# A mixture-of-experts block with routing and the shared expert in one stage, and the routed experts in two passes

## The chip, the cores and the metric

The kernel runs on one core of one Trainium2 chip. A core has TensorE (PE, its weight loads PEld), VectorE (DVE), ScalarE (ACT), GpSimd (POOL) and SyncE (SP); each takes its instructions in order, and they meet only through semaphores. The metric is the device time of one execution in microseconds. Before the change three runs took 3161.24, 3173.97 and 3190.70 us: the median is 3173.97 us.

## The reference, cut to what matters

One decoder layer on x of 16 x 512 tokens (8,192) of width 256, in float32. Self-attention and cross-attention come first and are untouched here. Then:

```python
def _swiglu(x, w1, w2, w3):
    return silu(x @ w1) * (x @ w3) @ w2
...
logits = x_flat @ router_w                    # x_flat = layernorm(x), 8 experts
scores = softmax(logits)
_, sel = top_k(scores + expert_bias, 2)
top_scores = take_along_axis(scores, sel, -1)
...
for e in range(E):                            # each token's two experts
    y_e = _swiglu(routed_input, w1[e], w2[e], w3[e])
...
out_experts = einsum('nk,nkd->nd', top_scores, unsorted)
shared_out = _swiglu(x_flat, sw1, sw2, sw3)   # a ninth expert for every token
x = x + (shared_out + out_experts)
```

All widths are 256. Every product is made from three products of a high and a low part of each operand (`hi*hi`, `hi*lo`, `lo*hi`), so a tile's up product is 6 matmuls of 512 columns and its down product 6 of 256.

## The kernel before, in words

`attention` writes its result `x2` to DRAM. `mixture` then runs three stages, each a block of its own that ends when all engines are done.

**Routing (`route`).** Tokens go by groups of 8 tiles of 128 (8 groups). For each group SP loads 1 MB; DVE takes mean and variance (L1279, L1282); POOL makes 1/sqrt (L1220, L1223); DVE writes the normalised rows (L1289); ACT copies them for the second choice (L1249); PE transposes (L1399); ACT copies the result; PE makes the logits (L1405); DVE picks two experts (L1298 to L1327); PE counts places in the experts' regions (L1412 to L1417); DVE turns these into row numbers (L1331 to L1339); POOL scatters the rows to the `regions` tensor in DRAM, 16 indirect DMAs a group (L1228). A row holds 256 values, the choice's score and its destination. In each group ACT and POOL also split one expert's weights into high and low parts (L1243, L1213). The groups hardly overlap: a group's routing starts after its normalisation, which waits for the `rstd` that POOL makes once its scatters for the group before are out. At the end 8 indirect DMAs write padding rows (L1234) and DVE makes the table `where`: the expert and start row of each 128-row tile.

**Routed experts (`swiglu`, names `e_`).** 136 tiles, a software pipeline in which slot s does the last step of tile s-4 and the first of tile s. SP loads a tile's rows from `regions` (L1540). PE transposes them, ACT and DVE split them; PE makes the up product; ACT takes tanh (L1614), DVE makes silu and the gate with two operations (L1656, L1660, with the score); PE transposes, ACT and DVE split; PE makes the down product; ACT copies it to `e_y` (L1625); POOL scatters it to `shares` in DRAM at the row that it read from the tile (L1580, L1586).

**Shared expert (`swiglu`, names `s_`).** 64 tiles through the same steps, with the mean, variance and normalisation made again; POOL adds the two shares and x (L1566, L1569), DVE adds the down product (L1675), SP stores the output.

The order on each engine is fixed by the lists of `(lag, step)` that `run_pipeline` walks: in each slot the steps stand in the list's order.

## Time and profile before

| quantity | value |
|---|---|
| runs | 3161.24, 3173.97, 3190.70 us |
| profiled execution, its time | 3183.62 us |
| its span, first to last instruction | 3181.8 us |
| attention | 0 to 2210.8 us |
| routing | 2210.8 to 2596.0 us |
| routed experts, 136 tiles | 2596.0 to 2982.0 us |
| shared expert, 64 tiles | 2982.0 to 3181.8 us |

The stages' limits are the first instruction of each in the timeline: the first load of `f_x_in`, of `e_rows` and of `s_rows`. Read the table with the busy shares: an engine that is busy most of a stage sets its pace; where none is, the stage is a chain of waits.

### The profile page before, as it was taken

The numbers are of one execution on the slowest core, as the hardware profiler recorded it, in microseconds if no ns is written. First come the engines' busy times: TensorE is split into PE (matmuls) and PEld (weight loads), VectorE is DVE, ScalarE is ACT, GpSimd is POOL, SyncE is SP. The second block draws the span as 40 slices with busy tenths as digits, with TensorE's granted clock in tenths as the row PEclk, the third lists the DMA queues.
The fourth block names the chain that finished last, engine by engine and source line by source line (L and its number), as shares of the span: only waits on it lengthen the run. The fifth ranks groups of instructions, "written<-read, shape, count | busy, mean of one in ns | idle before, by whom it ended". The sixth has DMA issues, their size and how long they took to land. (4 is left out here: it accounts for less than half of the span.)

```text
span 3181.8 us, 52714 instructions
## 1 busy us (share of the span) xinstructions
PE 2316.1 (73%) x13996; PEld 1550.0 (49%) x13997; DVE 1523.7 (48%) x4848; ACT 1009.1 (32%) x2211; POOL 676.6 (21%) x954
## 2 busy tenths in 40 slices
PE   3768878888787787887888878875222139999799
PEld 2435545445454454554544545443222138778677
DVE  4444535445355454454544545433332345555587
ACT  0223333333333333333333233331111114444454
POOL 0000101001011010010100101001444544444587
PEclk8658887787878878788777797886555569999899
DMA  5232242222422323224222242101222223333454
GB/s 112 53 39 55 47 68 61 34 54 47 74 54 34 63 65 47 54 34 81 61 34 54 34 84 58 27 15 34 96 88 88 87 90 97 94 98 95 127 179 149
DMA packets 167597, 219.76 MB, mean 69 GB/s; under 512 B 25472, under 2 KB 114608, under 8 KB 167472
## 3 DMA queue, kind: packets, MB, share of 16 engines
q1 hardware_dynamic: 154416, 182.69, 26.6%
q0 software_dynamic: 13056, 35.81, 3.2%
q14 instruction: 97, 0.79, 0.1%
q8 instruction: 28, 0.46, 0.1%
HBM read 130.12 MB, written 87.18 MB: 68 GB/s over the span
## 5 line engine op out<-in xcount | busy, mean ns | idle before, releaser
L606 ACT ACTIVATE probs<-scores_t 128x512 f32<-128x512 f32 (+1 forms) x896 | 438.2, 534 | 1065.1 <-PE scores_t L873 874.4
L708 DVE CUSTOM_DVE_ANT_0 scratch<-scores,row_mask 128x128 f32<-128x128 f32 (+3 forms) x1024 | 471.1, 488 | 470.3 <-PE scores L857 464.4
L857 PE MATMUL scores<-k_stack,q_stack 50*128 50x128 f32 (+3 forms) x1024 | 329.7, 501 | 212.6 <-DVE row_max L708 131.6
L550 POOL TENSOR_SCALAR rstd<-mean_var 128x4 f32<-128x4 f32 x32 | 7.9, 246 | 1849.3 <-DVE mean_var L677 1849.3
L867 PE MATMUL scores_t<-q_stack,k_stack 52*128 52x512 f32 (+3 forms) x1024 | 234.1, 463 | 148.6 <-DMA q_stack<-max_rows 96.8
L857 PEld LDWEIGHTS scores<-k_stack,q_stack 50*128 50x128 f32 x1024 | 162.8, 235 | 330.9 <-DVE row_max L708 208.7
L884 PE MATMUL outs<-probs,v_ones 128*32 128x512 f32 (+3 forms) x2048 | 240.5, 575 | 0.0
L867 PEld LDWEIGHTS scores_t<-q_stack,k_stack 52*128 52x128 f32 x1024 | 113.1, 212 | 256.8 <-issue 149.5
L1399 PE MATMUL r_turned<-f_eye,rows 128*128 128x128 f32 x128 | 29.1, 421 | 214.0 <-DVE rows L1289 214.0
L1586 POOL DMA_INDIRECT shares<-e_y,e_place x136 | 132.8, 977 | 215.9 <-issue 191.0
L1228 POOL DMA_INDIRECT regions<-rows,slot_no x128 | 124.1, 969 | 65.5 <-issue 38.4
L873 PE MATMUL scores_t<-eye_bf,tri_bf 64*128 64x64 bf16 x2048 | 134.8, 211 | 0.0
L1656 DVE SCALAR_TENSOR_TENSOR e_gated<-e_tanh,e_ups 128x256 f32<-128x256 f32 x136 | 57.3, 421 | 154.3 <-ACT e_tanh L1614 154.3
L1399 PEld LDWEIGHTS r_turned<-f_eye,rows 128*128 128x128 f32 x128 | 26.1, 226 | 214.8 <-DVE rows L1289 190.3
L697 DVE TENSOR_TENSOR feat_lo<-work,feat_hi 128x512 fp32r<-128x512 f32 x128 | 86.3, 690 | 91.5 <-ACT feat_hi L599 91.5
L719 DVE RECIPROCAL o_sum<-work 128x16 f32<-128x16 f32 x128 | 32.9, 257 | 178.3 <-PE work L826 170.3
L795 DVE TENSOR_REDUCE xrow_max<-scores 128x8 f32<-128x512 f32 x128 | 86.2, 685 | 52.7 <-PE scores L963 52.1
L599 ACT CAST feat_hi<-work 128x512 fp32r<-128x512 f32 x128 | 72.7, 588 | 117.5 <-PE work L826 117.3
L1694 PE MATMUL e_ups<-up_hi,e_x_lo 128*128 x272 | 108.5, 399 | 0.0
L1694 PE MATMUL e_ups<-up_lo,e_x_hi 128*128 x272 | 108.5, 399 | 0.0
L1694 PE MATMUL e_ups<-up_hi,e_x_hi 128*128 x272 | 108.3, 398 | 0.0
L884 PEld LDWEIGHTS outs<-probs,v_ones 128*32 128x32 f32 x2048 | 59.1, 128 | 82.6 <-issue 75.1
(279 smaller groups left out, 5484.1 us busy)
## 6 DMA issues: line engine op xcount, KB each, us to landing
stack_dram<-qk SPq DMA_DIRECT2D x64, 512.0 KB, 3.3
q_stack<-stack_dram SPq DMA_DIRECT2D x192, 128.0 KB, 6.7
k_stack<-stack_dram SPq DMA_DIRECT2D x192, 128.0 KB, 7.1
e_rows<-regions SPq DMA_DIRECT2D x136, 129.0 KB, 2.1
s_share<-shares SPq DMA_DIRECT2D x128, 128.0 KB, 2.1
x_in<-in_x SPq DMA_DIRECT2D x16, 512.0 KB, 3.5
x_res<-in_x SPq DMA_DIRECT2D x16, 512.0 KB, 5.2
x<-x_out SPq DMA_DIRECT2D x32, 256.0 KB, 2.3
```

The lines of the kernel that those rows point to most:

```text
L599: ins = act.copy(dst, src)
L606: act.activation(bank_of(probs, it, exp_done, n)[:, 0:width], bank_of(scores_t, it, exp_done, n)[:, 0:width], ACT.Exp).then_inc(exp_done.s ...
L697: ins = dve.tensor_tensor(dst, src, hi.bitcast(F32), ALU.subtract)
L708: dve.tensor_tensor_reduce(out=scratch[:, s, 0:w], in0=scores[s][:, 0:w], in1=row_mask[:, T - w:T], scale=1.0, scalar=LOWEST, op0=ALU.add, ...
L795: dve.tensor_reduce(xrow_max[:, n // 2, HC * (n % 2):HC * (n % 2 + 1)], bank_of(scores, it, scores_ready)[:].rearrange("p (h m) -> p h m", ...
L857: pe.matmul(bank[:, 0:w], q_stack[base:base + MAX_ROW, pair, t * P:(t + 1) * P], k_stack[base:base + MAX_ROW, pair, 0:w], start=True, stop ...
L867: pe.matmul(bank[:, col:col + w], k_stack[rows, pair, kt * P:(kt + 1) * P], q_stack[rows, pair, kt * P:T], start=True, stop=False)
L873: ins = pe.matmul(bank[:, at:at + HALF_ROWS], tri_bf[rows, part, :], eye_bf[rows, rows], start=False, stop=part == 1)
L884: ins = pe.matmul(outs[0][VW * j:VW * (j + 1), kt * P:T], v_ones[:, kt, h, :], tile[:, col:col + w], start=(k == 0), stop=(kt == 2), tile_ ...
L1228: pool.indirect_dma_start(regions, bass.IndirectOffsetOnAxis(slot_no[g % 2][:, j:j + 1], 0), rows[g % 2][:, j // RQ, j % RQ, :], None).the ...
L1586: pool.indirect_dma_start(shares, bass.IndirectOffsetOnAxis(place[r][:, 0:1], 0), y[r][:], None).then_inc(stored[r], 16)
L1694: ins = pe.matmul(bank_part, w, x, start=j == 0, stop=j == len(todo) - 1)
```

## The change

There are now two stages after attention.

**`route_and_share`** does routing and the shared expert together, by slots of one tile. 16 units of 4 tiles go through load, moments, rstd, normalise, transpose, logits, up, silu, hidden, down and output at the slots given by the constants (MOMENTS 3 ... OUTPUT 18 and 20, STORE 20); a group of 8 tiles goes through the routing arithmetic at slots 17 to 21 and its 16 scatters from slot 22 on, two per slot. There are 86 slots. A token's row is normalised once by DVE straight into the row that is scattered (no second copy), with both scores behind it, and goes to two of 16 regions, one set for first and one for second choices. The transposes yield both logits and the shared expert's input. Up products have weights as the stationary operand here, so that the hidden values need no transpose. The result plus x goes to `partial` in DRAM. DVE, no longer POOL, makes the low parts of the weights; silu is one ACT operation; the last expert's weights are split at the end, since their place holds hidden values until then. 16 indirect DMAs write padding rows.

**`experts`** runs 144 tiles: 72 with the first choices, 72 with the second. POOL gathers the tile's 128 rows of `partial` into `base` by an indirect DMA; DVE computes down product times score plus `base`; POOL scatters `base` back, to `partial` in the first pass and to `out` in the second. The second pass's first gather waits for all scatters of the first. ACT takes silu in one operation and DVE gates with one; ACT's copy of the down product is gone.

**POOL, expert stage.** Before (`e_y` down product, `e_place` destination rows, numbers are buffers; a tile u has buffer u mod 8):

```order
L1580 CAST e_place0<-e_rows0 128x1 [waits e_loaded0,e_stored0]
L1586 DMA shares<-e_y5,e_place5 18432x256 [waits e_place_ready,e_y_ready]
L1580 CAST e_place1<-e_rows1 128x1 [waits e_loaded1,e_stored1]
L1586 DMA shares<-e_y6,e_place6 18432x256 [waits e_place_ready,e_y_ready]
L1580 CAST e_place2<-e_rows2 128x1 [waits e_loaded2,e_stored2]
L1586 DMA shares<-e_y7,e_place7 18432x256 [waits e_place_ready,e_y_ready]
```

A tile has one indirect DMA, which waits for its result. Now (`e_base` is gathered from `partial` and scattered back):

```order
L1752 DMA partial<-e_base6,e_place6 10240x256 [waits e_y_ready]
L1745 DMA e_base7<-partial,e_place7 128x256 [waits e_place_ready]
L1736 CAST e_place1<-e_rows1 128x1 [waits e_loaded1,e_stored1]
L1752 DMA partial<-e_base7,e_place7 10240x256 [waits e_y_ready]
L1745 DMA e_base0<-partial,e_place0 128x256 [waits e_place_ready]
L1736 CAST e_place2<-e_rows2 128x1 [waits e_loaded2,e_stored2]
L1752 DMA partial<-e_base0,e_place0 10240x256 [waits e_y_ready]
L1745 DMA e_base1<-partial,e_place1 128x256 [waits e_place_ready]
L1736 CAST e_place3<-e_rows3 128x1 [waits e_loaded3,e_stored3]
```

A tile has two indirect DMAs. The scatter of buffer 7 stands behind the gather of buffer 7, with only the CAST of another tile between them, and the gather of buffer 0 stands behind the scatter of buffer 7.

**DVE, routing arithmetic of one group.** Before (the search for the two experts, `chosen`, then the scores):

```order
L1309 MAX top<-biased 128x8 [waits f_dve_step]
L1309 MAX top<-biased 128x8 x7
L1312 MAX_INDEX top_at<-top,biased 128x8 [waits f_dve_step]
L1312 MAX_INDEX top_at<-top,biased 128x8 x7
L1314 CAST top_no<-top_at 128x64 [waits f_dve_step]
L1316 TENSOR_TENSOR chosen<-expert_no,top_no 128x64 [waits f_dve_step]
L1316 TENSOR_TENSOR chosen<-expert_no,top_no 128x64
L1320 TENSOR_TENSOR chosen_bf<-chosen 128x64 [waits f_dve_step]
```

Nothing else stands among these. Now, the slot that holds `choice_of`, and the next slot (`f_x_in` takes the output, `f_feat_lo`, `f_hid`, `down_hi` are the shared expert's operands; `down_hi` is here the space of the hidden low part):

```order
L1441 MAX_INDEX top_at<-top,biased 128x8 x8
L1443 CAST picked<-top_at 128x8x8 [waits f_dve_step]
L1445 TENSOR_TENSOR chosen<-expert_no,picked 128x8x8 [waits f_dve_step]
L1445 TENSOR_TENSOR chosen<-expert_no,picked 128x8x8
L1448 CAST chosen_bf<-chosen 128x128 [waits f_dve_step]
L1452 TENSOR_TENSOR picked<-chosen,weight 128x8x8 x2
L1454 TENSOR_REDUCE rows0<-picked 128x8x2 [waits f_dve_step]
L1418 TENSOR_TENSOR f_x_in0<-r_downs1,f_x_in0 128x512 [waits r_downs_ready,f_dve_step]
L1402 TENSOR_TENSOR f_feat_lo1<-r_turned,f_feat_hi1 128x512 [waits f_hi_done]
L1408 TENSOR_TENSOR f_hid0<-f_hid0,r_ups0 128x512 [waits r_ups_ready,silu_done]
L1412 TENSOR_TENSOR down_hi<-f_hid0,up_hi 128x512 [waits r_hid_hi_done]
```

The shared expert's four wide operations of 128x512 follow the group's search, and the matching ones stand in every second slot.

The diff, cut to its core:

```diff
 UNROLL = 8
-ROW = D + 2
+ROW = D + 3
 TOKENS = B * T
-PAIRS = 2 * TOKENS
 REGION = TOKENS + P
-SLOT_TILES = -(-(PAIRS // P + E - 1) // UNROLL) * UNROLL
-PAD_TILES = SLOT_TILES - PAIRS // P
+PASS_TILES = -(-(TOKENS // P + E - 1) // UNROLL) * UNROLL
+PAD_TILES = PASS_TILES - TOKENS // P
+PAD_ROWS = 2 * E * REGION
...
+def run_passes(engine, stages):
...
+            u = s - lag
+            if 0 <= u < 2 * PASS_TILES:
+                stage(u, u % UNROLL, u // PASS_TILES)
+    first = max(2 * UNROLL, UNROLL)
+    for s in range(first):
+        slot(s)
+    for k in range(2):
+        begin = first if k == 0 else PASS_TILES + UNROLL
+        with engine.Fori(begin // UNROLL, (k + 1) * PASS_TILES // UNROLL) as i:
+            for s in range(UNROLL):
+                for lag, stage in stages:
+                    stage(UNROLL * i + (s - lag), (s - lag) % UNROLL, k)
+        if k == 0:
+            for s in range(PASS_TILES, PASS_TILES + UNROLL):
+                slot(s)
...
+        where = sb("where", [P, 2, 2 * PASS_TILES], U32)
+        regions = nc.dram_tensor("regions", (PAD_ROWS + PAD_TILES * P, ROW), F32, kind="Internal").ap()
+        partial = nc.dram_tensor("partial", (TOKENS + 2 * PAD_TILES * P, D), F32, kind="Internal").ap()
         weights = (up_hi, up_lo, down_hi, down_lo)
-        route(nc, a, x2_dram, weights, eye, where, regions)
-        swiglu(nc, weights, eye, where=where, regions=regions, shares=shares)
-        swiglu(nc, weights, eye, x2_dram=x2_dram, shares=shares, out=out)
-def route(nc, a, x2_dram, weights, eye, where, regions):
+        route_and_share(nc, a, x2_dram, weights, eye, where, regions, partial)
+        experts(nc, weights, eye, where, regions, partial, out)
...
+UT = 4
+UNITS = TOKENS // (UT * P)
+XB = 6
+RB = 4
+SPLIT_ORDER = [E] + list(range(E))
+LAST = E - 1
+MOMENTS, RSTD, NORM = 3, 4, 5
+TURN = (6, 8)
+LOGITS = 9
+UP, SILU, HIDDEN = 10, (11, 13), (12, 14)
+DOWN, OUTPUT = 16, (18, 20)
+STORE = 20
+TOP, SCORES, CHOICE, RANKS, PLACES, SCATTER = 17, 18, 19, 20, 21, 22
+SLOTS_OF_SHARED = UT * (UNITS - 1) + STORE + 1
+LAST_SLOT = max(SLOTS_OF_SHARED, RQ * (RG - 1) + SCATTER + RQ)
...
-            def split(e):
...
-            for g in range(RG):
-                pool.wait_ge(var_ready.sem, var_ready.at(g, 1))
...
-                pool.wait_ge(rows_copied.sem, rows_copied.at(g, 1))
-                pool.wait_ge(slots_ready.sem, slots_ready.at(g, 1))
-                for j in range(2 * RQ):
-                    pool.indirect_dma_start(
-                        regions, bass.IndirectOffsetOnAxis(slot_no[g % 2][:, j:j + 1], 0),
-                        rows[g % 2][:, j // RQ, j % RQ, :], None).then_inc(scattered[g % 2].sem, 16)
...
+            for s in range(LAST_SLOT):
+                u = unit_at(s, RSTD)
+                if u is not None:
+                    n = u % 2
+                    pool.wait_ge(moments_done, u + 1)
+                    pool.tensor_scalar(rstd[n][:], mean_var[n][:, :, 1], EPS, None, ALU.add)\
+                        .then_inc(pool_step, 1)
+                    pool.wait_ge(pool_step, u + 1)
+                    pool.tensor_tensor(rstd[n][:], rstd[n][:], power[:], ALU.pow).then_inc(rstd_ready, 1)
+                g, q = divmod(s - SCATTER, RQ)
+                if 0 <= g < RG:
+                    if q == 0:
+                        pool.wait_ge(slots_ready, g + 1)
+                    for k in range(2):
+                        pool.indirect_dma_start(
+                            regions, bass.IndirectOffsetOnAxis(slot_no[g % RB][:, 2 * q + k:2 * q + k + 1], 0),
+                            rows[g % RB][:, q, :], None).then_inc(scattered[g % RB], 16)
             pool.wait_ge(pads_ready, 1)
-            for e in range(E):
-                pool.indirect_dma_start(regions, bass.IndirectOffsetOnAxis(pad_no[:, e:e + 1], 0),
-                                        rows[0][:, 0, e, :], None).then_inc(scattered[0].sem, 16)
-            pool.wait_ge(scattered[0].sem, scattered[0].at(RG // 2, 0) + 16 * E)
-            pool.wait_ge(scattered[1].sem, scattered[1].at(RG // 2, 0))
+            for j in range(RK):
+                pool.indirect_dma_start(regions, bass.IndirectOffsetOnAxis(pad_no[:, j:j + 1], 0),
...
+                        act.activation(hid[c], ups[(4 * u + 2 * c) % 3][:], ACT.Silu).then_inc(silu_done, 1)
...
+            act.wait_ge(downs_ready, 2 * UNITS)
+            split(NE - 1)
...
+            def split(n):
+                e = SPLIT_ORDER[n]
+                dve.wait_ge(w_hi_done, n + 1)
+                dve.tensor_tensor(up_lo[:, e], raw_up[:], up_hi[:, e].bitcast(F32), ALU.subtract)
+                dve.tensor_tensor(down_lo[:, e], raw_down[:], down_hi[:, e].bitcast(F32),
+                                  ALU.subtract).then_inc(w_lo_done, 1)
...
+            def normalise(u):
+                g, n = u // 2, u % 2
+                dve.wait_ge(rstd_ready, u + 1)
+                if u == 2 * (RB - 1):
+                    dve.wait_ge(pad_tiles_stored, 3 * 16)
+                if g >= RB and u % 2 == 0:
+                    dve.wait_ge(scattered[g % RB], 2 * RQ * 16 * (g // RB))
+                for q in range(UT):
+                    ins = dve.tensor_scalar(rows[g % RB][:, UT * (u % 2) + q, 0:D], x_in[u % XB][:, q, :],
+                                            mean_var[n][:, q, 0:1], rstd[n][:, q:q + 1],
+                                            ALU.subtract, ALU.mult)
+                ins.then_inc(norm_done, 1)
+            def lo_part(u, c):
+                dve.wait_ge(hi_done, 2 * u + c + 1)
+                dve.tensor_tensor(feat_lo[u % 2][:, c, :], turned[:], feat_hi[u % 2][:, c, :].bitcast(F32),
+                                  ALU.subtract).then_inc(lo_done, 1)
+            def hidden(u, c):
+                dve.wait_ge(silu_done, 2 * u + c + 1)
+                dve.wait_ge(ups_ready, 4 * u + 2 * c + 2)
+                dve.tensor_tensor(hid[c], hid[c], ups[(4 * u + 2 * c + 1) % 3][:], ALU.mult).then_inc(hidden_done, 1)
+            def hidden_lo(u, c):
+                dve.wait_ge(hid_hi_done, 2 * u + c + 1)
+                dve.tensor_tensor(hid_lo[u % 2][c], hid[c], hid_hi[u % 2][:, c, :].bitcast(F32),
+                                  ALU.subtract).then_inc(hid_lo_done, 1)
+            def output(u, h):
+                dve.wait_ge(downs_ready, 2 * u + h + 1)
+                x = x_in[u % XB][:, 2 * h:2 * h + 2, :].rearrange("p q d -> p (q d)")
+                dve.tensor_tensor(x, downs[h][:], x, ALU.add).then_inc(output_done, 1)
...
+            for s in range(LAST_SLOT):
+                g = group_at(s, TOP)
+                if g is not None:
+                    top_of(g)
+                for h in range(2):
+                    u = unit_at(s, OUTPUT[h])
+                    if u is not None:
+                        output(u, h)
+                for c in range(NC):
+                    u = unit_at(s, TURN[c])
+                    if u is not None:
+                        lo_part(u, c)
+                u = unit_at(s, NORM)
+                if u is not None:
+                    normalise(u)
+                u = unit_at(s, MOMENTS)
+                if u is not None:
+                    moments(u)
+                for c in range(2):
+                    u = unit_at(s, HIDDEN[c])
+                    if u is not None:
+                        hidden(u, c)
+                g = group_at(s, SCORES)
+                if g is not None:
+                    scores_of(g)
+                g = group_at(s, CHOICE)
+                if g is not None:
+                    choice_of(g)
+                g = group_at(s, PLACES)
+                if g is not None:
+                    places_of(g)
+                for c in range(2):
+                    u = unit_at(s, HIDDEN[c])
+                    if u is not None:
+                        hidden_lo(u, c)
+                n = split_at(s)
+                if n is not None:
+                    split(n)
+            split(NE - 1)
...
+            def read_place(u, r, k):
+                pool.wait_ge(loaded[r], times(u, r))
+                wait_stored(pool, u, r)
+                pool.sem_inc(pool_pause, 1)
+                pool.tensor_copy(place[r][:], rows[r][:, D + 2:D + 3]).then_inc(place_ready.sem, 1)
+            def gather(u, r, k):
+                if isinstance(u, int) and u == PASS_TILES:
+                    for n in range(UNROLL):
+                        pool.wait_ge(stored[n], 16 * (PASS_TILES // UNROLL))
+                pool.wait_ge(place_ready.sem, place_ready.at(u, 1))
+                pool.sem_inc(pool_pause, 1)
+                pool.indirect_dma_start(base[r][:], None, partial,
+                                        bass.IndirectOffsetOnAxis(place[r][:, 0:1], 0)).then_inc(based[r], 16)
+            def scatter(u, r, k):
+                pool.wait_ge(y_ready.sem, y_ready.at(u, 1))
+                pool.sem_inc(pool_pause, 1)
+                if k == 0:
+                    pool.indirect_dma_start(partial, bass.IndirectOffsetOnAxis(place[r][:, 0:1], 0),
+                                            base[r][:], None).then_inc(stored[r], 16)
+                else:
+                    pool.indirect_dma_start(out_rows, bass.IndirectOffsetOnAxis(place[r][:, 0:1], 0),
+                                            base[r][:], None, bounds_check=TOKENS - 1, oob_is_err=False)\
+                        .then_inc(stored[r], 16)
+            run_passes(pool, ((4, scatter), (3, gather), (1, read_place)))
...
+                act.activation(silu[s][:], ups[s][:, 0:HID], ACT.Silu).then_inc(silu_done.sem, 1)
...
+                dve.wait_ge(silu_done.sem, silu_done.at(u, 1))
+                dve.tensor_tensor(hidden[s][:], silu[s][:], ups[s][:, HID:2 * HID], ALU.mult)\
...
-                dve.wait_ge(shares_added.sem, shares_added.at(u, 1))
-                wait_stored(dve, u, r)
-                dve.tensor_tensor(y[r][:], downs[r % 2][:, 0:D], total[r][:], ALU.add)\
-                    .then_inc(y_ready.sem, 1)
-            if shared:
-                run_pipeline(dve, units, ((5, hidden_part), (2, x_part), (6, output), (0, moments),
-                                          (3, gate)))
-            else:
-                run_pipeline(dve, units, ((3, hidden_part), (0, x_part), (1, gate)))
+                dve.wait_ge(based[r], times(u, r))
+                dve.scalar_tensor_tensor(out=base[r][:], in0=downs[r % 2][:, 0:D],
+                                         scalar=rows[r][:, D + k:D + k + 1], in1=base[r][:],
+                                         op0=ALU.mult, op1=ALU.add).then_inc(y_ready.sem, 1)
+            run_passes(dve, ((3, hidden_part), (0, x_part), (4, output), (1, gate)))
```

## Rows read from the trace of the kernel before

**Rows 1.** Page: span and number of instructions.
```profile
span 3181.8 us, 52714 instructions
```

**Rows 2.** Windows: length; busy PE, PEld, DVE, ACT, POOL; PEclk, DMA share, GB/s.
```profile
0.00:2210.80 2210.80, 1696.63 (x10284) 1033.01 (x10285) 1037.07 (x3281) 682.76 (x1345) 178.61 (x190) 0.79 0.28 52
2210.80:2596.00 385.20, 77.02 (x512) 72.58 (x512) 121.46 (x575) 47.57 (x66) 179.51 (x172) 0.52 0.27 91
2596.00:2982.00 386.00, 362.58 (x2176) 300.82 (x2176) 213.44 (x544) 182.18 (x544) 159.71 (x273) 0.98 0.31 93
2982.00:3181.80 199.80, 179.87 (x1024) 143.55 (x1024) 151.69 (x448) 96.56 (x256) 158.79 (x320) 0.97 0.56 169
```

**Rows 3.** Timeline, expert stage, POOL: start, length, operation, idle before.
```profile
2610.15 0.98 POOL L1586 DMA_INDIRECT shares<-e_y,e_place  x1 [7.78 <-ACT e_y L1625]
```

**Rows 4.** Timeline, expert stage, ACT.
```profile
2608.95 0.38 ACT L1625 COPY e_y<-e_downs 128x256 f32<-128x256 f32 x1 [0.22 <-PE e_downs L1694]
```

**Rows 5.** Timeline, routing stage, POOL: two scatters that wait for nothing.
```profile
2519.08 0.96 POOL L1228 DMA_INDIRECT regions<-rows,slot_no  x1 [0.30 <-issue]
2520.34 0.96 POOL L1228 DMA_INDIRECT regions<-rows,slot_no  x1 [0.30 <-issue]
```

**Rows 6.** DMA view: issues, engine, count, KB each, us from issue to landing.
```profile
e_rows<-regions SPq DMA_DIRECT2D x136, 129.0 KB, 2.1
...
out<-s_y SPq DMA_DIRECT2D x64, 128.0 KB, 1.7
...
shares<-e_y,e_place POOLq DMA_INDIRECT x136, 2.4
```

**Rows 7.** Lines, expert stage: count, busy, mean ns, idle before.
```profile
L1660 DVE SCALAR_TENSOR_TENSOR e_hidden<-e_gated,e_rows,e_ups 128x256 f32<-128x256 f32 x136 | 65.4, 481 | 4.8
```

**Rows 8.** Tile e_ups: count, min/median/max ns, first and last start.
```profile
L1694 PE MATMUL e_ups<-up_hi,e_x_hi x272: 388/394/790, 2600.1 to 2970.0; 128*128 x136
```

**Rows 9.** Timeline, routing stage, DVE: eight tiles' moments, normalisation, and routing arithmetic.
```profile
2219.30 2.70 DVE L1279 BATCH_NORM_STATS2 f_stats<-f_x_in 128x6 f32<-128x256 f32 x8
2222.04 0.64 DVE L1282 BATCH_NORM_AGGREGATE f_mean_var<-f_stats 128x2 f32<-128x6 f32 x8
2229.08 2.67 DVE L1289 TENSOR_SCALAR rows<-f_x_in,f_mean_var,f_rstd 128x256 f32<-128x256 f32 x8 [6.40 <-POOL f_rstd L1223]
...
2548.45 0.22 DVE L1298 TENSOR_REDUCE top_logit<-logit_bank 128x8 f32<-128x64 f32 x1 [8.33 <-PE logit_bank L1405]
...
2556.66 0.17 DVE L1339 CAST slot_no<-slot 128x16 uint32<-128x16 f32 x1
```

**Rows 10.** Lines, around the routing stage: DVE's wide operations.
```profile
L697 DVE TENSOR_TENSOR feat_lo<-work,feat_hi 128x512 fp32r<-128x512 f32 x2 | 1.3, 686 | 1.4 <-ACT feat_hi L599 1.4
...
L1378 DVE TENSOR_TENSOR jumped<-passed,jump 128x1088 f32<-128x1088 f32 x1 | 1.3, 1281 | 0.0
```

**Rows 11.** Timeline, PE, four places: logits, transposes, logits, and up products.
```profile
2236.23 7.00 PE L1405 MATMUL logit_bank<-router,f_feat 128*128 128x8 f32 x32 [0.68 <-ACT f_feat L1253]
...
2540.02 3.68 PE L1399 MATMUL r_turned<-f_eye,rows 128*128 128x128 f32 x16 [27.05 <-DVE rows L1289]
2544.37 4.05 PE L1405 MATMUL logit_bank<-router,f_feat 128*128 128x8 f32 x32 [0.68 <-ACT f_feat L1253]
...
2601.14 0.63 PE L1694 MATMUL e_ups<-up_lo,e_x_hi 128*128 x1
2601.56 0.63 PE L1694 MATMUL e_ups<-up_hi,e_x_hi 128*128 x1
...
2801.21 0.40 PE L1694 MATMUL e_ups<-up_hi,e_x_hi 128*128 x1
2801.44 0.39 PE L1694 MATMUL e_ups<-up_hi,e_x_lo 128*128 x1
```

**Rows 12.** Timeline, end of the routing stage, POOL and SPq.
```profile
2588.71 0.96 POOL L1234 DMA_INDIRECT regions<-rows,pad_no  x1 [0.30 <-issue]
2596.04 3.01 SPq L1540 DMA_DIRECT2D e_rows<-regions  x3
```

More of the change, by code:

```diff
@@ L1015 @@
 RG = TOKENS // (RQ * P)
+RK = 2 * E
 class Flow:
@@ new lines, in _ @@
+            for k in range(2):
+                upto = biased if k else weight
+                link(dve.tensor_tensor(upto[:], up_to[:], by_pass(tiles, k).to_broadcast([P, E, E]), ALU.mult))
+                link(dve.tensor_reduce(end_tile[:, k, :], upto[:], AX.X, ALU.add))
+            link(dve.memset(first[:], 0.0))
+            link(dve.tensor_scalar(first[:, :, 1:E + 1], end_tile, -float(P), None, ALU.mult))
+            link(dve.tensor_tensor(first[:], first[:], region_start[:], ALU.add))
@@ new lines, in logits_of @@
+            def logits_of(u, q):
+                g = u // 2
+                if q == 0:
+                    pe.wait_ge(feat_copied, 2 * u + 2)
+                    if g and u % 2 == 0:
+                        pe.wait_ge(logits_read, g)
+                at = E * (UT * (u % 2) + q)
+                for c in range(NC):
+                    ins = pe.matmul(logit_bank[:, at:at + E], feat[(2 * u + c) % 3][:, q * P:(q + 1) * P],
+                                    router[:, c, :], start=c == 0, stop=c == NC - 1)
+                if q == UT - 1:
+                    ins.then_inc(logits_ready, 1)
@@ new lines, in down @@
+            def down(u, t):
+                if t == 0:
+                    pe.wait_ge(hid_lo_done, 2 * u + 2)
+                h, n = t // 2, u % 2
+                if u and t % 2 == 0:
+                    pe.wait_ge(output_done, 2 * (u - 1) + h + 1)
+                part = slice(t * P, (t + 1) * P)
+                todo = [(x[:, part], w[:, E, c, :]) for c in range(2) for x, w in
+                        ((hid_hi[n][:, c, :], down_hi), (hid_lo[n][c], down_hi), (hid_hi[n][:, c, :], down_lo))]
+                for j, (x, w) in enumerate(todo):
+                    ins = pe.matmul(downs[h][:, D * (t % 2):D * (t % 2 + 1)], x, w,
+                                    start=j == 0, stop=j == len(todo) - 1)
+                if t % 2:
+                    ins.then_inc(downs_ready, 1)
@@ L1422, in swiglu @@
-def swiglu(nc, weights, eye, where=None, regions=None, shares=None, x2_dram=None, out=None):
-    shared = x2_dram is not None
-    name = "s_" if shared else "e_"
+                    u = unit_at(s, TURN[c])
+                    if u is not None:
+                        turn(u, c)
+                part = part_at(s, DOWN)
+                if part is not None:
+                    down(*part)
+                g = group_at(s, RANKS)
+                if g is not None:
+                    ranks_of(g)
@@ L1430, in swiglu, with experts @@
+                part = part_at(s, UP)
+                if part is not None:
+                    up(*part)
+                part = part_at(s, LOGITS)
+                if part is not None:
+                    logits_of(*part)
+def experts(nc, weights, eye, where, regions, partial, out):
     up_hi, up_lo, down_hi, down_lo = weights
-    units = TOKENS // P if shared else SLOT_TILES
     ctx = ExitStack()
@@ new lines, in _ @@
+            with sp.Fori(0, 2 * PASS_TILES // UNROLL) as i:
+                for r in range(UNROLL):
+                    u = UNROLL * i + r
+                    sp.wait_ge(place_ready.sem, place_ready.at(u, 1 - UNROLL))
+                    sp.wait_ge(y_ready.sem, y_ready.at(u, 1 - UNROLL))
+                    row = sp.value_load(where[0:1, 0, bass.ds(u, 1)], min_val=0,
+                                        max_val=PAD_ROWS + (PAD_TILES - 1) * P)
+                    sp.dma_start(rows[r][:], regions[bass.ds(row, P), :]).then_inc(loaded[r], 16)
```

696 lines of the change are left out of this document (312 added, 384 removed).

## The prediction

> **What bounds the kernel now.** I read the span first [rows 1], then busy times by stage [rows 2], then in each stage the timeline. The execution took 3183.6 us for a span of 3181.8; the three stages after attention take 385.2 + 386.0 + 199.8 = 971.0 us of it, and only these change.
>
> In the routing stage no engine is busy half the time [rows 2]: POOL 180 of 385 us, DVE 121, PE 77 at a granted clock of 0.52. It is a chain of waits, as the 8.33 us and 27.05 us of idle time ahead of DVE's `top_logit` and PE's transposes show [rows 9, 11]. The expert stage is different: PE is busy 363 of 386 us at clock 0.98 [rows 2], and a tile takes (2970.0 - 2600.1) / 135.5 = 2.73 us [rows 8]; POOL's one scatter a tile fits in. The shared stage is also PE's, 180 of 200 us, 3.1 us a tile.
>
> So the change can gain most of the routing stage's idle time by laying the shared expert into it. What it pays with is in the expert stage: 144 tiles instead of 136, and on POOL a second indirect DMA per tile.
>
> **The expert stage after.** On POOL the gather of tile u, a CAST, the scatter of tile u and the gather of tile u+1 follow each other. The scatter waits for DVE's `output`, and that waits for the gather. All this is in series, so the time of a tile is the time around this circle:
>
> - gather, from its start on POOL to landing: L. The trace has no gather. It has an indirect scatter to DRAM of the same 128 KB, 2.4 us from issue to landing, of which POOL is busy 0.98 [rows 3, 6]. Direct loads from DRAM land in 2.1 us and direct stores in 1.7 [rows 6]; a load costs 0.4 more. I take L = 2.4 + 0.4 = 2.8. Bounds: 2.0 if the difference counts the other way, 3.2 if twice.
> - DVE's `output`, an operation with a scalar column and one input in PSUM like L1660: 0.48 [rows 7].
> - From the producer's end to the waiting indirect DMA's start on POOL: `e_y` ended at 2608.95 + 0.38 = 2609.33, the scatter began at 2610.15: 0.82 [rows 3, 4].
> - Scatter busy 0.98, and 0.30 to the next indirect DMA [rows 3, 5]: 1.28. The CAST lies beside the gather's landing.
>
> Sum: 2.8 + 0.48 + 0.82 + 1.28 = 5.38 us a tile, against 2.73 now. The bounds: 2.0 gives 4.58; 3.2, with 0.82 in place of 0.30 ahead of the gather as well (it also has a wait, though for a value long reached), gives 6.30.
>
> PE's own work hardly changes (same matmuls) and DVE's and ACT's shrinks: ACT's copy of the down product and one of DVE's gate operations go, which costs nothing to the path now and gains nothing then. Neither is late: PE has one slot of lead over DVE (`down` of the next tile needs only what DVE does before it waits in `output`). PE's clock will fall, since about 2.7 of 5.4 us are busy; at the low level an up matmul takes 0.42 us instead of 0.23 [rows 11], so a tile's 2.7 us become at most 4.9, still under 5.38. If the circle were shorter than 4.9, this would be the next limit.
>
> The start and end of the stage: 386.0 - 136 x 2.73 = 15 us, plus 3 us where the second pass's first gather waits for the last scatter to land. Stage: 144 x 5.38 + 18 = 793 us, against 386: **+407**.
>
> The Trainium skill, page "DMA: Bandwidth & Descriptors", section "Anatomy of one DMA — SWDGE (gpsimd) path", says that most of a software DMA's fixed cost is the receipt from the memory written, and that this is longest for HBM. By that the gather, which writes on chip, lands sooner than the scatter; the direct DMAs here, load 2.1 against store 1.7, point the other way [rows 6], which is why I side with the row.
>
> **The joint stage after.** Its steady part is 64 slots in which one quarter of an up product comes (slots 10 to 73). Work in a group of 8 slots:
>
> - DVE: moments 2.70 + 0.64, normalisation 2.67, routing arithmetic 2548.45 to 2556.83 = 8.4 [rows 9]; sixteen 128x512 operations (low parts, hidden, hidden low parts, output) at 0.69 = 11.0; a weight split of 1,536 columns, by 1,088 in 1.28, 1.8 [rows 10]. Sum 27.2 us, 3.4 a slot.
> - PE at the high level: 48 up matmuls at 0.23 and 48 down at half that, as they have half the columns, 16.6; logits 4.05, transposes 3.68, ranks under 1: 25 us [rows 11]. At the low level 48 x (0.42 + 0.21) + 7.00 + 3.68 + 1 = 42 us, 5.3 a slot.
> - POOL: 16 scatters at 1.26 = 20.2 [rows 5] and two short `rstd` pairs. Below DVE.
> - ACT: sixteen 512-column operations, at DVE's 0.69 or less 11 us, one weight split, one Exp, and a table load ahead of Exp and of Silu. The load's price is not in these rows; its place is one of about 15 idle us a group. I cost it at nothing; should the tables cost more than that idle time, ACT becomes the limit.
>
> DVE is the longest. In each slot with `hidden` it also waits while ACT makes the high part it then subtracts, up to 0.6 us four times a group: 29.6. I take 30.4 us, 3.8 a slot, with bounds 3.4 (DVE alone) and 5.3 (PE at the low level).
>
> Head: constants, first weights and first unit through slots 0 to 9. Loads end near 2219 as now, the first split (on DVE 1.8 us) about 6 us later and the first unit's chain takes 10: 24 us. Tail: from the last up product to the last group's places about 10, its 16 scatters 20, 16 padding scatters 20, and from the last of these to the next stage's first load 2596.04 - 2588.71 = 7.3 [rows 12]: 58. Output, last weight split and the table `where` run on SP, ACT and DVE under those 40 us of POOL; if POOL were faster, the split would be late next.
>
> Joint stage: 24 + 64 x 3.8 + 58 = 325 us, against 385.2 + 199.8 = 585.0: **-260**. Bounds 300 and 421.
>
> **Sum.** 3183.6 - 260 + 407 = 3331 us against the profiled execution. The median of the runs is 3174.0, 9.6 lower, so I forecast **3321**, given as 3320.
>
> **Rivals.**
>
> 1. *Quick landing.* L = 2.0: 4.58 a tile, stage 678, sum 3183.6 - 260 + 292, less 9.6: 3206, just at one per cent. For it: the rule cited above. Against: load and store in rows 6. 12%.
> 2. *Faster.* The 0.82 us is mostly latency that the sequencer hides when it stands at the wait for long, and 0.30 remains; with L = 2.0 the circle is 2.0 + 0.48 + 0.30 + 1.28 = 4.06, stage 603, joint stage at its bound of 300: 3174 - 285 + 217 = 3106. It decides from a circle of (585 + 386 - 325 - 18) / 144 = 4.36 us down. For it: no gather in the trace. Against: POOL stands at this wait now too and needs 0.82, and PE's low level would hold the tile above 4.36. 10%.
> 3. *PE at the low level in the joint stage.* If PE's waits for DVE (two of the eight slots hold 10 us of DVE's work) drop the clock, slots take up to 5.3 us: 421, sum 3417. For it: the routing stage has 0.52 [rows 2]. Against: the shared stage runs at 0.97 with PE 90% busy, and here PE is busy 80%. 9%.
> 4. *Slow gather.* 6.30 a tile: stage 925, sum 3453. 8%.
> 5. *The gather is hidden*, since it is issued one slot ahead of its use. Then 2.73 to 2.9 us a tile and the kernel ends near 2950. Nothing but the slot numbers speaks for it: the slot's length is set by this queue, and in it the scatter stands right behind the gather. 1%.
>
> **The numbers.** The serial gather as summed: 60%. The likeliest case gives 3320; its own spread is some 60 us to both sides (0.4 us a tile is 58). The range from 3195 to 3435 leaves out rivals 2, 5 and part of 4. One per cent, about what a measurement of this kernel tells from no change, is 32 us. Faster 0.11 (rivals 2, 5), same 0.12 (mostly rival 1), slower 0.77.
>
> **What would show each step.** In the new profile: the expert stage near 790 us, POOL's starts of gather to scatter about 4.1 us apart and scatter to gather 1.28; DVE's largest idle time ahead of `e_base`, released by the DMA; landing of `e_base<-partial` 2.8 us; PE's clock well under 0.98 there. The joint stage near 325 us with DVE at 80% or more busy before its tail and a PE clock over 0.9. I am wrong if gather and scatter of one tile overlap in time, if `e_base` lands under 2.2 us, or if the joint stage takes over 400 us.

## The result, and the profile after

The changed kernel is **slower**: median 3382.3 us of four runs (3355.41 to 3403.85) against 3178.7 us of four runs of the kernel before (3161.24 to 3190.70). The ratio is 1.064, with a 95% interval of 1.055 to 1.073. The forecast was 3320 us in a range of 3195 to 3435, and slower with a chance of 0.77.

The profiled execution took 3355.41 us. Its windows by stage, then the joint stage cut at the first and the last up product (columns as in [rows 2]: length, busy time of PE, PEld, DVE, ACT and POOL, granted clock, DMA share, GB/s):

```profile
span 3353.6 us, 50252 instructions
```
```profile
0.00:2196.30 2196.30, 1684.29 (x10284) 1024.75 (x10285) 1035.69 (x3281) 681.61 (x1345) 178.47 (x190) 0.79 0.28 52
2196.30:2544.60 348.30, 214.46 (x1280) 188.26 (x1280) 206.47 (x722) 107.37 (x170) 173.24 (x180) 0.78 0.42 134
2544.60:3353.60 809.00, 500.79 (x2304) 395.94 (x2304) 213.13 (x576) 154.46 (x433) 314.39 (x432) 0.84 0.22 69
...
2196.30:2232.00 35.70, 3.98 (x17) 3.15 (x17) 12.95 (x32) 5.17 (x8) 4.73 (x8) 0.50 0.78 241
2232.00:2479.20 247.20, 203.12 (x1212) 178.47 (x1211) 169.72 (x613) 99.73 (x158) 125.04 (x130) 0.88 0.38 123
2479.20:2544.60 65.40, 7.35 (x55) 6.64 (x53) 23.80 (x77) 2.46 (x5) 43.48 (x43) 0.57 0.34 117
```

Against [rows 2], routing and shared expert together went from 585.0 us to 348.3, which gives 236.7 back. The routed experts went from 386.0 to 809.0, which costs 423.0. With the 14.5 us by which attention happened to be shorter in this execution, the three make 171.8 us, the difference of the two profiled times.

In the expert stage no engine is busy more than 62% of the time. The timeline shows why; two tiles, on POOL and then on DVE (start, length, operation, idle time before it and what ended it):

```profile
2840.87 0.98 POOL L1745 DMA_INDIRECT e_base<-partial,e_place  x1 [0.30 <-issue]
2841.86 0.20 POOL L1736 CAST e_place<-e_rows 128x1 uint32<-128x1 f32 x1
2844.96 0.99 POOL L1752 DMA_INDIRECT partial<-e_base,e_place  x1 [2.90 <-DVE e_base L1813]
2846.26 0.98 POOL L1745 DMA_INDIRECT e_base<-partial,e_place  x1 [0.30 <-issue]
```
```profile
2843.68 0.48 DVE L1813 SCALAR_TENSOR_TENSOR e_base<-e_downs,e_rows,e_base 128x256 f32<-128x256 f32 x1 [3.91 <-DMA e_base<-partial,e_place]
```

Follow the circle. The gather starts at 2840.87, and DVE's operation starts when it has landed, at 2843.68: 2.81 us. It takes 0.48. The scatter starts at 2844.96, 0.80 after DVE's end. The next gather starts 1.30 after that. The sum is 5.39 us a tile. The page says the same in three other places: its chain that ended last, its costliest groups, and its DMA issues.

```profile
DMA 12%; issue 7%; DVE 2%; POOL 2%; POOLq 1%; PE 0%; SPq 0%; DVEq 0%; ACT 0%
...
L1813 DVE SCALAR_TENSOR_TENSOR e_base<-e_downs,e_rows,e_base 128x256 f32<-128x256 f32 x144 | 69.6, 484 | 574.3 <-DMA e_base<-partial,e_place 574.3
L1745 POOL DMA_INDIRECT e_base<-partial,e_place x144 | 142.1, 987 | 46.5 <-issue 43.3
L1756 POOL DMA_INDIRECT out<-e_base,e_place x72 | 72.2, 1002 | 217.3 <-DVE e_base L1813 205.0
```
```profile
e_base<-partial,e_place POOLq DMA_INDIRECT x144, 2.7
partial<-e_base,e_place POOLq DMA_INDIRECT x72, 2.6
out<-e_base,e_place POOLq DMA_INDIRECT x72, 2.6
```

DVE idles 574.3 us ahead of `e_base`, 4.0 us a tile, until the gather has landed, and POOL idles until DVE is done. Over the stage the gathers start 5.52 us apart on average ((3338.9 - 2549.1) / 143). Half of these steps are 5.42 us or less; the average also holds the first step, 10.94, the one into the second pass, 8.39, and two of 7.68 and 7.88, whose cause is open.

### The profile page after: what moved, and what is told of

It is laid out like the page before. It is cut to its first block and busy times, and to the rows that moved or that the text cites. A ratio compares the mean times of both kernels' runs of the same rounds, so it can differ in the third digit from the quotient of the medians.

```text
span 3353.6 us, 50252 instructions
## 1 busy us (share of the span) xinstructions
PE 2399.5 (72%) x13868; PEld 1609.0 (48%) x13869; DVE 1455.3 (43%) x4579; ACT 943.4 (28%) x1948; POOL 666.1 (20%) x801
## 5 line engine op out<-in xcount | busy, mean ns | idle before, releaser
L1813 DVE SCALAR_TENSOR_TENSOR e_base<-e_downs,e_rows,e_base 128x256 f32<-128x256 f32 x144 | 69.6, 484 | 574.3 <-DMA e_base<-partial,e_place 574.3
L1867 PE MATMUL e_turned<-f_eye,e_hidden 128*128 128x128 f32 x288 | 73.2, 342 | 281.6 <-DVE e_hidden L1801 281.6
L1867 PEld LDWEIGHTS e_turned<-f_eye,e_hidden 128*128 128x128 f32 x288 | 32.4, 156 | 346.1 <-DVE e_hidden L1801 310.3
L1745 POOL DMA_INDIRECT e_base<-partial,e_place x144 | 142.1, 987 | 46.5 <-issue 43.3
L1776 ACT ACTIVATE e_silu<-e_ups 128x256 f32<-128x256 f32 x144 | 55.2, 383 | 320.7 <-PE e_ups L1828 320.7
L1781 ACT CAST e_hid_hi<-e_turned 128x256 fp32r<-128x256 f32 x144 | 53.6, 372 | 300.6 <-PE e_turned L1867 300.6
L1828 PE MATMUL e_ups<-up_hi,e_x_hi 128*128 x288 | 134.9, 469 | 0.0
L1828 PE MATMUL e_ups<-up_hi,e_x_lo 128*128 x288 | 130.8, 454 | 0.0
L1828 PE MATMUL e_downs<-down_hi,e_hid_hi 128*128 x288 | 113.3, 394 | 3.5 <-DVE e_hid_lo L1807 3.5
L1756 POOL DMA_INDIRECT out<-e_base,e_place x72 | 72.2, 1002 | 217.3 <-DVE e_base L1813 205.0
```

What stands on the lines that cost most here:

```text
L1745: pool.indirect_dma_start(base[r][:], None, partial, bass.IndirectOffsetOnAxis(place[r][:, 0:1], 0)).then_inc(based[r], 16)
L1756: pool.indirect_dma_start(out_rows, bass.IndirectOffsetOnAxis(place[r][:, 0:1], 0), base[r][:], None, bounds_check=TOKENS - 1, oob_is_err= ...
L1813: dve.scalar_tensor_tensor(out=base[r][:], in0=downs[r % 2][:, 0:D], scalar=rows[r][:, D + k:D + k + 1], in1=base[r][:], op0=ALU.mult, op1 ...
L1828: ins = pe.matmul(bank_part, w, x, start=j == 0, stop=j == len(todo) - 1)
L1867: ins = pe.transpose(turned[s][:, c * P:(c + 1) * P], hidden[s][:, c * P:(c + 1) * P], eye[:])
```

## The experiments

Each kernel is the changed one with the edit shown. Profiled executions are compared stage by stage, since attention, in which nothing differs, took 2196 to 2266 us in them. Only the first and the seventh kernel below were run more than once; the others are read from one execution each. The joint stage's parts are cut as above: head to the first up product, steady part to the last, tail to the first load of `e_rows`.

Theory 1: the expert stage is slow because gather and scatter of one tile stand behind each other in POOL's in-order queue, so that all latencies are in series. Theory 2: two software DMAs a tile are slow in themselves, wherever they stand. Theories 3 and 4 are on the joint stage's pace: DVE's sum of work, or an in-order queue with its waits. The others are named where they come.

### The gather two slots ahead of its scatter

```diff
-            run_passes(pool, ((4, scatter), (3, gather), (1, read_place)))
+            run_passes(pool, ((4, scatter), (4, late), (2, gather), (1, read_place)))
```

The step `late` holds the second pass's first two gathers back until all of the first pass's scatters have landed.

> Only the order on POOL in the expert stage changes: the gather of a tile is issued two slots, not one, ahead of its scatter, so that another tile's scatter and gather stand between them; the first two gathers of the second pass follow its last scatter of the first pass. Number and size of the DMAs are the same. Theory 1 (the circle gather, landing, DVE, scatter, gather of the next tile in POOL's order sets the tile's time): two tiles now share one circle of about 5.4 us, so a tile takes 2.7 to 3.0 us, PE is near 90% busy again, the expert stage falls from 809 us to 415 to 450 us and the whole kernel to 2960 to 3010 us, below the kernel before. Theory 2 (two software DMAs a tile are slow by themselves, through POOL's time for descriptors or through the DMA engines' load): the tile stays above 4.5 us and the stage above 650 us whatever the order.

Measured: 3001.05 us median of four runs (2976.98 to 3014.08), 0.942 of the kernel before, interval 0.935 to 0.949. The expert stage's window, and POOL in it:

```profile
2567.20:2993.40 426.20, 385.98 (x2304) 320.61 (x2304) 218.71 (x576) 140.54 (x433) 312.94 (x432) 0.97 0.42 131
```
```profile
2699.38 1.01 POOL L1760 DMA_INDIRECT partial<-e_base,e_place  x1 [0.22 <-POOL e_place L1736]
2700.69 0.96 POOL L1741 DMA_INDIRECT e_base<-partial,e_place  x1 [0.31 <-issue]
2701.66 0.20 POOL L1736 CAST e_place<-e_rows 128x1 uint32<-128x1 f32 x1
2702.02 1.01 POOL L1760 DMA_INDIRECT partial<-e_base,e_place  x1 [0.16 <-POOL e_place L1736]
```

The same 144 gathers and 144 scatters, with the same busy time on POOL (312.9 us against 314.4), now take 2.86 us a tile on average, and the stage 426.2 us in place of 809.0. POOL idles 0.16 to 0.31 us between operations where it idled 2.90. PE is busy 386 of 426 us. **Theory 1 holds and theory 2 falls.** This version beats both kernels.

### The gather ahead of the scatter of the tile before

```diff
-            run_passes(pool, ((4, scatter), (3, gather), (1, read_place)))
+            run_passes(pool, ((3, gather), (4, scatter), (4, late), (1, read_place)))
```

The slot numbers stay as they were; only the order inside the slot is turned, so that one other tile's scatter stands between the gather and the scatter of a tile.

> The smallest edit: in POOL's list the gather (still lag 3) stands ahead of the scatter (lag 4), so the gather of tile u+1 is issued before the scatter of tile u; the first gather of the second pass follows the last scatter of the first. Theory 1: two tiles share a circle again, tile 2.8 to 3.0 us, expert stage 420 to 455 us. Theory 2: above 650 us. If only the distance in slots counted and not the queue's order, this would stay near 800 us, since the gather is in the same slot as before.

Measured: expert stage 429.7 us, 2.87 a tile, PE's clock 0.96. What matters is not the slot number but what stands between gather and scatter in the queue, and one scatter is enough.

### No gather

DVE takes the row in place of `e_base`, and POOL only scatters; the output then lacks the shared expert's and the first choice's part.

> The gather is left out, and DVE adds the tile's input row in its place, so the output lacks the shared expert's result and the first choice's. POOL has one indirect DMA a tile, as before the change. Theory 1: the tile returns to PE's pace, 2.7 to 2.8 us, expert stage 400 to 415 us; what the reordered kernels have above this is what a gather costs when its landing is covered. Theory 2 expects about the same here, but a gap of over 200 us to the reordered kernels.

Measured: expert stage 405.5 us, 2.71 a tile, PE busy 381.8. So a gather that is out of the way costs 21 to 24 us in the whole stage, 0.15 us a tile, and the serial one 403.5.

### DVE's moments twice

Only the statistics are taken twice (`bn_stats`), not their aggregation.

```diff
                 for q in range(UT):
                     ins = dve.bn_stats(stats[n][:, q, :], x_in[u % XB][:, q, :])
+                link(ins)
+                for q in range(UT):
+                    ins = dve.bn_stats(stats[n][:, q, :], x_in[u % XB][:, q, :])
```

> In the joint stage DVE takes each tile's batch-norm statistics twice: 16 times four operations, together about 1.4 us a unit or 22 us in all; the expert stage is as in the changed kernel. Theory 3 (DVE sets the slot's time, as the prediction had it): the joint stage grows from 348 us by 18 to 25 us. Theory 4 (PE, or the waits of ACT for PE, set it; DVE was busy only 170 of the 247 us of the steady part): it grows by under 8 us.

Measured: joint stage 356.4 us, steady part 256.7. The three kernels above, whose joint stage has no edit, have 345.0, 342.0 and 344.0, and the changed kernel 348.3; so 22 us more work of DVE (busy 228.9 us in place of 206.5) gave 8 to 14. Less than DVE's sum would give, and not nothing.

### PE's up products with a fourth term

```diff
-                         (up_hi[:, E, c, m:m + P], feat_lo))]
+                         (up_hi[:, E, c, m:m + P], feat_lo), (up_lo[:, E, c, m:m + P], feat_lo))]
```

> Joint stage: what sets its 3.86 us a slot? The edit adds a fourth matmul (low part of the weights by low part of the rows) to each of the two 128-row halves of an up product's contraction, 2 more of 512 columns in each of the 64 steady slots (so one small term more in the products). Theory 3 (the DVE's sum sets the pace): PE is busy 82% of the steady part, so its added 64 x 2 x 0.23 = 29 us fall mostly into its idle time: the joint stage grows by under 10 us. Theory 4 (no engine alone; the pace is PE's in-order queue with its waits for ACT and DVE, in which PE's own work counts nearly in full): the joint stage grows by 20 to 35 us, to 365 to 385. Doubling of DVE's moments, 22 us more work, gave 8 to 12. The expert stage is untouched, 805 to 815.

Measured: joint stage 361.0 us, 12.7 more than the changed kernel's 348.3 and up to 19 more than that of the three other kernels whose joint stage has no edit. Steady part 261.7 us:

```profile
2272.40:2534.10 261.70, 226.72 (x1339) 197.94 (x1338) 170.34 (x613) 99.87 (x159) 125.49 (x131) 0.91 0.36 118
```

Neither forecast. PE is busy 23.6 us longer, and the steady part 14.5 longer: about three fifths of the work counts, where theory 3 gave under a third and theory 4 as good as all.

### The second expert's weights earlier in SP's queue

```diff
-            for u in range(1, XB):
+            load_x(1)
+            load_x(2)
+            load_weights(1)
+            for u in range(3, XB):
                 load_x(u)
```

> Joint stage, its first 35.7 us. The edit puts the load of the second expert's weights in SP's queue behind the third load of f_x_in; before, it stood behind all six and behind the padding stores. Theory 5 (the second weights arrive late, since they queue behind 5 MB of other transfers, and ACT and DVE stand at them while the first unit waits behind): the head falls to 25 to 29 us, the joint stage to 337 to 342. Theory 6 (the head is the chain of the first unit's own steps through slots 0 to 9, or the DMA share of 0.78 there, which the order does not change): the head stays at 34 to 37 and the joint stage at 342 to 349.

Measured: head 28.7 us in place of 35.7, joint stage 337.8. In the changed kernel DVE waited for these weights ahead of the first unit's `f_feat_lo`, and here it doesn't. First the changed kernel's timeline, then this one's:

```profile
2219.76 0.38 DVE L1384 BATCH_NORM_AGGREGATE f_mean_var<-f_stats 128x2 f32<-128x6 f32 x4
2227.43 1.23 DVE L1373 TENSOR_TENSOR up_lo<-raw_up,up_hi 128x1024 fp32r<-128x1024 f32 x1 [7.30 <-ACT down_hi L1316]
```
```profile
2257.94 0.38 DVE L1387 BATCH_NORM_AGGREGATE f_mean_var<-f_stats 128x2 f32<-128x6 f32 x4
2258.24 1.19 DVE L1376 TENSOR_TENSOR up_lo<-raw_up,up_hi 128x1024 fp32r<-128x1024 f32 x1
```

Theory 5 holds: a wait of 7.30 us went, and the head is 7.0 us shorter.

### Both edits

The gather two slots ahead, and the weights earlier.

> The two edits together: gather two slots ahead of its scatter, and the second weights earlier. If they are independent, as theories 1 and 5 together say, the expert stage is at 2.86 us a tile, 424 to 430 us, and the time is that of the gather two ahead (3001) less what the head gives, 6 to 10 us: 2985 to 3000, a ratio to the kernel before of 0.936 to 0.943. If theory 6 holds for the head it is 2995 to 3010.

Measured: 2999.03 us median of six runs (2975.97 to 3007.24), 0.939 of the kernel before, interval 0.935 to 0.944. Joint stage 338.2 us with a head of 28.5, expert stage 427.5: in the trace the two edits add up, and that is what is shown. The 7 us of the second are too few to be seen between two medians taken beside different runs. Against the changed kernel as it was, this is 11% less time.

### The weights' low parts on POOL again

POOL, no longer DVE, makes them, in the slot in which DVE searches for the experts.

> Joint stage with the low parts of the weights made by POOL, as in the kernel before, at the slot in which DVE searches for the two experts. Two questions. (a) Why did DVE's routing arithmetic cost 8.4 us a group before and little over half of that after the change: theory 7, POOL's subtraction of 128x1024 beside it held DVE's small operations up (then the CAST of top_at, 0.20 us after the change, or the operations just beside it, take 0.9 or more in some groups again, while POOL's subtraction runs); theory 8, it was the shape or type of the operations themselves (then they stay at 0.20 and 0.36 us). (b) The pace: DVE's work falls by 1.8 us a group and POOL's grows by 2.9. Under theory 3 (DVE sets the pace) the joint stage falls by 5 to 12 us, under theory 4 it stays within 6 us of 345. POOL's scatters then run later and the tail may be longer by 3 to 10 us.

Measured: joint stage 371.1 us, 22.8 more than the changed kernel's. Neither theory 3 nor theory 4 had that: DVE was to have less work. The timeline shows what happened, DVE and then POOL:

```profile
2400.10 0.20 DVE L1437 RECIPROCAL weight_sum<-weight_sum 128x8 f32<-128x8 f32 x1
2400.34 2.49 DVE L1438 TENSOR_TENSOR weight<-weight,weight_sum 128x64 f32<-128x64 f32 x1
2402.87 0.23 DVE L1439 TENSOR_TENSOR biased<-weight,expert_bias 128x64 f32<-128x64 f32 x1
```
```profile
2399.10 2.40 POOL L1286 TENSOR_TENSOR up_lo<-raw_up,up_hi 128x1024 fp32r<-128x1024 f32 x1
2401.47 1.28 POOL L1287 TENSOR_TENSOR down_lo<-raw_down,down_hi 128x512 fp32r<-128x512 f32 x1
```

An operation on 128x64 takes 2.49 us, to within 0.1 us of the end of POOL's second subtraction. By the view of its line (count, shortest, median and longest in ns) it takes 0.23 to 4.18 us over the eight groups; in the changed kernel it is always 0.22:

```profile
L1438 DVE TENSOR_TENSOR weight<-weight,weight_sum x8: 226/2486/4176, 2293.2 to 2530.9; 128x64 f32<-128x64 f32 x8
```
```profile
L1433 DVE TENSOR_TENSOR weight<-weight,weight_sum x8: 224/224/228, 2263.2 to 2481.0; 128x64 f32<-128x64 f32 x8
```

The same operation, of the same shape and type, takes 0.22 us where POOL subtracts nothing, so shape and type (theory 8) don't explain its length. Theory 7, that POOL's subtraction holds small operations of DVE up, holds, though on another operation than the one it named: the CAST did not lie beside it here and stayed at 0.20 us. The kernel before shows the named one, inside the stretch that [rows 9] leave out, DVE and then POOL:

```profile
2552.16 0.98 DVE L1314 CAST top_no<-top_at 128x64 f32<-128x64 uint32 x1
2553.18 1.35 DVE L1316 TENSOR_TENSOR chosen<-expert_no,top_no 128x64 f32<-128x64 f32 x2
```
```profile
2550.76 2.34 POOL L1213 TENSOR_TENSOR up_lo<-raw_up,up_hi 128x1024 fp32r<-128x1024 f32 x1 [13.50 <-ACT down_hi L1244]
2553.05 1.26 POOL L1214 TENSOR_TENSOR down_lo<-raw_down,down_hi 128x512 fp32r<-128x512 f32 x1
```

In the changed kernel, where POOL subtracts no weights, the two steps take 0.20 and 0.36 us. The Trainium skill, page "SBUF — State Buffer", section "Who interferes with whom", says that a VectorE instruction with two inputs in SBUF contends with a GpSimd instruction that reads SBUF, that a copy or cast in a two-port mode contends with GpSimd too, and that whichever comes second is blocked whole. The trace agrees in the kinds: the delayed operations are a CAST and operations with two inputs in SBUF, each beside subtractions of 1.3 to 2.4 us on POOL; in which mode the CAST ran, the trace does not show. In the order it agrees only in part: the longest of the eight, 4.18 us, started at 2472.00, POOL's subtraction 0.47 later, and DVE's operation was the one held, until the second subtraction had ended (2476.09).

The whole 22.8 us is not DVE's lengthened operation alone. In the steady part it is PE's: its waits grow by 11.1 us (rank counts, waiting for `chosen_bf`, from 4.2 to 13.4, and `r_downs`, waiting for `f_hid_lo`, from nothing to 4.1, against 2.2 less for `r_turned`), and its own busy time by 8.6 at a clock of 0.85 against 0.88, with the same matmuls.

## Why the prediction was right, and where not

**Expert stage: right in mechanism and nearly in size.** Predicted 2.8 + 0.48 + 0.82 + 1.28 = 5.38 us a tile; measured 2.81 + 0.48 + 0.80 + 1.30 = 5.39. The gather's landing, which the trace of before did not have, was bounded by the nearest rows [rows 6] and came out at 2.7 in the middle of all 144. By the rule of the Trainium skill on the receipt, cited in the prediction, the gather would land sooner than a scatter; here scatters of the same size landed in 2.6 us, gathers in 2.7, so the trace does not agree. Rivals 1 and 2, which needed a landing of 2.0, have no ground, nor has rival 5, since DVE idles 4.0 us a tile until the gather has landed. Rival 4 has none either: the gather did not need a wake-up of its own (0.30 ahead of it, as summed). The stage took 809.0 us, not 793. The 143 steps from gather to gather took 20 us more than 143 x 5.38. Of that 5.6 lie in the first step and 3.0 in the one into the second pass, where the prediction had its 18 us for start and end, 4.8 in the two of 7.68 and 7.88, and the rest is spread over the others.

**Joint stage: the total fair, its reasons partly wrong.** Predicted 24 + 243 + 58 = 325; measured 35.7 + 247.2 + 65.4 = 348.3.

- *Head, 24 against 35.7: the step that failed is a queue left out.* The sum had the first weights and the first unit, but the second expert's weights stand in SP's queue behind five more loads of 512 KB and three padding stores, and ACT and DVE wait for them in order ahead of the first unit's next step. SP issued them at 2214.62, 18.3 us into the stage. Moving them gave 7.0 us of the 11.7. The other 4.7 are the first unit's chain, taken as 10 us: the first split ended 14.3 us into the stage in both kernels, as summed, and with the weights moved the first up product still started 14.4 us after that.
- *Steady part, 3.8 us a slot against 3.86: the number held by luck, since its reason did not.* "DVE is the longest", at 80% or more busy, is wrong: DVE is busy 170 of 247 us, 69%, and PE 203, 82%. DVE's sum of 27.2 us a group was too high; it is 21.2 on average. Of the 6.0 us, 1.8 come from the routing arithmetic, read at 8.4 from a stretch in which POOL held it up. The rest has three sources: durations were added although one operation starts before the one before it has ended (0.69 us long, 0.61 apart); the 8.4 were a stretch with waits in it, not busy time; and the steady part, cut at the up products, holds the moments and the arithmetic of seven groups, not eight, as two lines of it show:

```profile
L1381 DVE BATCH_NORM_STATS2 f_stats<-f_x_in 128x6 f32<-128x256 f32 x56 | 19.6, 411 | 0.0
L1433 DVE TENSOR_TENSOR weight<-weight,weight_sum 128x64 f32<-128x64 f32 x7 | 1.6, 224 | 0.2
```

  Cut into eight parts of 30.9 us, DVE is busy 16.8 us in the first, 19.1 in the last and 21.0 to 23.5 in the six between, still under PE's 23.0 to 27.9 in all but one of the eight. The term for PE, 25 us a group, is right: 203.12 / 8 = 25.4.
- What sets the pace can be read from PE's waits in the steady part (line, who is waited for, us in all, times, longest):

```profile
PE r_turned L1568 <- DVE rows L1395: 24.6, 14, 3.4
PE logit_bank L1598 <- DVE logits L1424: 15.3, 7, 2.2
PE rank_bank L1606 <- DVE chosen_bf L1448: 4.2, 4, 2.3
```

  PE's busy 203.1 and these 44.1 us are the 247.2 us. The same sum holds in the experiments: 226.7 + 34.8 with the fourth term (more matmuls, and shorter waits, since DVE had more time), 205.6 + 51.1 with the moments twice, 211.8 + 55.2 with the split on POOL. Work added on either engine counts in part, because it changes how long the other one is waited for. Theories 3 and 4 were each too simple: PE's work and DVE's latency at three places take turns.
- *Clock.* Forecast over 0.9 before the tail; it was 0.88, and 0.89 to 0.90 in the kernels with a steady part of 244 us. Rival 3, the low level throughout, is out.
- *Tail, 58 against 65.4.* POOL had not caught up: from 2479.2 to 2515.5 it issued without a pause, 26 scatters where I had counted 10 us of waiting and then 16, so the last groups' backlog costs 36.3 us in place of 30. About 2.5 of these are six scatters that took longer than 0.97. Then come 16 padding scatters, and the next stage's first load 10.2 us after the last of them started, against 7.3.

**The sum.** The two stages' terms were 16 and 23 us too low. That is 39 of the 62 us between 3320 and 3382.3. The other 23 lie in attention: if the changed kernel's stages take the profiled 1157.3 us in its median run too, attention took about 2223 us there, 22 more than the same reckoning gives for the median that was forecast from (3174.0 - 971.0 - 1.8 = 2201). In the nine traces of changed kernels it took 2196.3 to 2265.5 us, 2225.5 in the middle, with PE's clock at 0.77 to 0.79. Its code is the same. Whether what follows attention changes its clock in the next execution, or whether the kernel before varies as much (its runs span 3161 to 3208 us), stays open.

## What to carry to other kernels

Where one in-order queue issues both a fetch and the store that depends on it, write the circle down: the fetch's landing, the consumer, the wake-up and the issue are in series unless another item's store stands between the two. One place further ahead turned 809 us into 426, with the same instructions. A gain in one stage (237 us here) doesn't pay for such a circle in a longer loop, and both can be had once the order is mended. When work is to be summed for an engine, read each operation's length where nothing else runs beside it, and count the queue ahead of every load that the first unit waits for.

## What the hardware showed that was not expected

- A covered gather of 128 KB costs 0.15 us a tile, and POOL issues two indirect DMAs and a CAST every 2.64 us at its fastest. At 2.86 us a tile on average POOL and PE (2.68 busy) are then both near their limit.
- A subtraction of 128x1024 on POOL and the one of 128x512 behind it stretched a 128x64 operation of DVE from 0.22 us to 2.49, and once to 4.18.
- It seems to go the other way too. In the changed kernel's tail a scatter on POOL takes 1.97 us, not 0.96, beside a subtraction on DVE with two inputs in SBUF, and five more take 1.02 to 1.66 beside such operations. No run takes the operation away, so the cause is argued from the overlap alone. POOL, then DVE:

```profile
2497.99 0.96 POOL L1297 DMA_INDIRECT regions<-rows,slot_no  x1 [0.30 <-issue]
2499.25 1.97 POOL L1297 DMA_INDIRECT regions<-rows,slot_no  x1 [0.30 <-issue]
```
```profile
2499.16 1.23 DVE L1373 TENSOR_TENSOR up_lo<-raw_up,up_hi 128x1024 fp32r<-128x1024 f32 x1 [9.02 <-ACT down_hi L1316]
2500.30 0.68 DVE L1374 TENSOR_TENSOR down_lo<-raw_down,down_hi 128x512 fp32r<-128x512 f32 x1
```

- ACT's table load, which the prediction left without a price, takes 1.28 us and comes twice a group; ACT had room for it (busy 100 of 247 us).
